# Edge sums of a graph kernel: two slots of edge attributes share one load of stationary columns

**Profile.** How to read it: one execution, slowest core, us unless ns; L and a number is a source line. 1 busy time by engine, 2 the same in 40 slices (tenths; PEclk the granted TensorE clock), 3 DMA queues, 4 the chain that set the end, 5 groups by cost and what they waited for, 6 DMA issues and landing times. The chain is left out here.

```text
span 1166.6 us, 21101 instructions
## 1 busy us (share of the span) xinstructions
PE 1052.0 (90%) x8433; PEld 655.3 (56%) x8433; DVE 711.7 (61%) x1415; ACT 368.6 (32%) x733; POOL 108.5 (9%) x125
## 2 busy tenths in 40 slices
PE   0259999999999997999999999998989998999993
PEld 0248988989999984545555444444434444444442
DVE  5798989899899853623433755544464554334434
ACT  2475667776676530200000110113320204200000
POOL 4122222232211110000000000000000000000001
PEclk9768988989898898999999999998989998999996
DMA  6325546546455338983685526665026665037740
GB/s 163 54 73 190 182 127 216 195 142 224 131 176 166 109 151 270 417 282 120 266 319 180 227 84 270 241 248 221 14 100 254 255 234 221 19 136 282 285 170 22
DMA packets 67310, 216.89 MB, mean 186 GB/s; under 512 B 32176, under 2 KB 45227, under 8 KB 53667
## 3 DMA queue, kind: packets, MB, share of 16 engines
q1 hardware_dynamic: 59188, 164.51, 39.7%
q0 software_dynamic: 8016, 50.95, 12.1%
HBM read 170.68 MB, written 44.74 MB: 185 GB/s over the span
## 5 line engine op out<-in xcount | busy, mean ns | idle before, releaser
L1325 PE MATMUL PM<-Aring,Xop 128*128 128x512 fp8e4 (+1 forms) x1960 | 399.8, 364 | 0.0
L1325 PEld LDWEIGHTS PM<-Aring,Xop 128*128 128x128 f16 x1960 | 181.7, 98 | 218.5 <-issue 18.7
L1850 ACT ACTIVATE F<-PH,bag 64x512 f32<-64x512 f32 (+1 forms) x39 | 25.5, 658 | 374.8 <-PE PH L1544 374.7
L1325 PE MATMUL PM<-Ares,Xop 128*128 128x512 fp8e4 x588 | 136.2, 386 | 2.9 <-ACT Xop L1889 1.4
L773 PE MATMUL PW<-Aring 128*128 128x52 fp8e4 (+3 forms) x2151 | 114.7, 216 | 18.3 <-ACT F L837 16.9
L773 PEld LDWEIGHTS PW<-Aring 128*128 128x128 fp8e4 x2151 | 110.5, 103 | 21.5 <-ACT F L837 18.5
L786 PE MATMUL PA<-Ares,ea 128*128 128x32 f16 x1867 | 112.3, 235 | 0.0
L786 PEld LDWEIGHTS PA<-Ares,ea 128*128 128x128 f16 x1867 | 108.4, 116 | 0.0
L1683 DVE TENSOR_SCALAR S<-PM 128x256 f32<-128x256 f32 (+1 forms) x75 | 31.3, 418 | 114.9 <-PE PM L1325 97.2
L1325 PEld LDWEIGHTS PM<-Ares,Xop 128*128 128x128 f16 x588 | 55.8, 99 | 70.5 <-issue 7.4
L837 ACT ACTIVATE F<-PW 128x392 uint16<-128x392 f32 x196 | 85.0, 508 | 6.0 <-PE PW L773 3.7
(11 more groups left out here) (154 smaller groups left out, 1159.8 us busy)
## 6 DMA issues: line engine op xcount, KB each, us to landing
Aring<-adj SPq DMA_DIRECT2D x72, 1568.0 KB, 9.8
adj<-Aring POOLq DMA_DIRECT2D x12, 1568.0 KB, 6.1
adj<-Xop POOLq DMA_DIRECT2D x12, 1568.0 KB, 6.6
Ares<-adj SPq DMA_DIRECT2D x6, 1568.0 KB, 22.0
rc<-ea_sum SPq DMA_DIRECT2D x36, 128.0 KB, 5.7
eaf<-in_erow SPq DMA_DIRECT2D x62, 51.0 KB
Aring<-adj SPq DMA_DIRECT2D x4, 784.0 KB, 4.4
rc<-rc_d SPq DMA_DIRECT2D x12, 256.0 KB, 10.3
```

The costliest lines, as they stand in the source:

```text
L1325: last = nc.tensor.matmul(o, x[:, h, :], rhs, start=h == 0, stop=h == NT - 1)
L1850: nc.scalar.activation(F[0:64, c:c + w], PH[b % 2][0:64, 0:w], ACT.Relu, bias=t["bag"][:, 4 + conv:5 + conv]).then_inc(s_hr, 1)
```

**Old kernel.**

| | before |
|---|---|
| median of 3 runs | 1168.31 us (1167.57 to 1171.08) |
| the profiled execution | 1168.37 us, span 1166.6 us |
| TensorE busy in the span | 1052.0 us (90%) |
| VectorE busy | 711.7 us (61%) |
| ScalarE busy | 368.6 us (32%) |
| mean granted clock of TensorE | 0.933 of full speed |

**Task.**

```python
m = jnp.concatenate([x[dst_f], x[src_f], ea_f], axis=1) @ W.T + b
agg = jax.ops.segment_sum(m, dst_f, num_segments=n)      # holds segment_sum(ea_f) @ W_ea.T
...
cnt = jax.ops.segment_sum(jnp.ones((src.shape[0], 1), x.dtype), dst, num_segments=n_nodes)
mean = agg / jnp.maximum(cnt, 1.0)
```

**Patch.** Two neighbouring slots lie in one group of 66 stationary columns: 32 of the even slot, 32 of the odd slot, and ones behind them. One matmul takes the group against the 64 interleaved one-hot columns of both slots. Even result columns hold the even slot's sums in rows 0 to 31, odd ones the odd slot's in rows 32 to 63; the count is in row 64. Where the two slots belong to different windows, or one column set has been begun and the other hasn't, the matmul is cut in two. ScalarE takes the result out in four copies, and GpSimd adds the odd part to the even one ahead of the store. Loaded rows have four places instead of three. VectorE subtracts the float16 part in place, and ScalarE scales the remainder behind its evacuations of the round (`low`).

```diff
+PJ[-1] += sum(PJ) % 2
+GW = 66
...
+RE = 4
+LANDED = [sum(16 * len(PIECES[c]) for c in range(i % RE, i + 1, RE)) for i in range(NCH)]
+def steps():
+    found, seen = [], {w: set() for w in range(NPW)}
+    for c in range(NCH):
+        slots = PSLOT[c * CH:c * CH + CH]
+        whole = []
+        for i, (w, j) in enumerate(slots):
+            if whole and whole[-1][0] == w and i % 2:
+                whole[-1][3] += 1
+            else:
+                whole.append([w, i // 2, i % 2, i % 2 + 1, j])
+        for i in range(len(whole) - 1):
+            (w, _, e, f, j), (w2, _, e2, f2, _) = whole[i:i + 2]
+            if w == w2 and j == 0 and f - e < 2 and f2 - e2 == 2:
+                whole[i], whole[i + 1] = whole[i + 1], whole[i]
+        cuts = []
+        for w, g, e0, e1, _ in whole:
+            e = e0
+            while e < e1:
+                f = e + 1
+                while f < e1 and (f in seen[w]) == (e in seen[w]):
+                    f += 1
+                cuts.append([w, g, e, f, not seen[w], False])
+                seen[w] |= set(range(e, f))
+                e = f
+        found.append(cuts)
...
-        eaf = sb("eaf", [128, 3, CH, 17])
-        eax = sb("eax", [128, 2, CH, 16])
+        eaf = sb("eaf", [128, RE, CH, 17])
+        odd = sb("odd", [33, 2, SW])
...
                         g.wait_ge(s_eas, st + 1)
+                        nc.gpsimd.tensor_tensor(eas[:, st % 2, 0:n], eas[:, st % 2, 0:n], odd[:, st % 2, 0:n],
+                                                ALU.add).then_inc(s_add, 1)
+                        g.wait_ge(s_add, st + 1)
...
                 v.wait_ge(s_hi, c + 1)
-                nc.vector.scalar_tensor_tensor(ea16[:, r, 0:n, 16:32], ea16[:, r, 0:n, 0:16], -LO, eax[:, c % 2, 0:n, :],
-                                               ALU.mult, ALU.add).then_inc(s_lo, 1)
+                x = eaf[:, c % RE, 0:n, 0:16].rearrange("p (g s) c -> p g s c", s=2)
+                nc.vector.tensor_tensor(x, x, part(r, n, 0), ALU.subtract).then_inc(s_rest, 1)
...
                     pe.wait_ge(s_lo, c + 1)
-                    n = min(CH, NPS - c * CH)
-                    for i in range(n):
-                        w, j = PSLOT[c * CH + i]
-                        st = w // 8
-                        if j == 0 and w % 8 == 0 and st >= 2:
+                    for w, j, e, f, start, stop in STEPS[c]:
+                        st, o = w // 8, w % 8 * 2 * PD
+                        if start and w % 8 == 0 and st >= 2:
                             pe.wait_ge(s_eas, st - 1)
-                        last = nc.tensor.matmul(PA[st % 2][:, w % 8 * PD:w % 8 * PD + PD],
-                                                ea_flat[:, c % 4, i * 33:i * 33 + 128], ohd[:, c % 4, :, i],
-                                                start=j == 0, stop=j == PJ[w] - 1)
+                        last = nc.tensor.matmul(
+                            PA[st % 2][:, o:o + 2 * PD].rearrange("p (d e) -> p d e", e=2)[:, :, e:f],
+                            ea_flat[:, c % 4, j * GW:j * GW + 128], ohd[:, c % 4, j, :, e:f], start=start, stop=stop)
...
-                if c >= 2:
-                    act.wait_ge(s_lo, c - 1)
-                nc.scalar.copy(ea16[:, r, 0:n, 0:16], eaf[:, c % 3, 0:n, 0:16])
-                nc.scalar.mul(eax[:, c % 2, 0:n, :], eaf[:, c % 3, 0:n, 0:16], LO).then_inc(s_hi, 1)
+                nc.scalar.copy(part(r, n, 0),
+                               eaf[:, c % RE, 0:n, 0:16].rearrange("p (g s) c -> p g s c", s=2)).then_inc(s_hi, 1)
+
+            def low(c):
+                n = min(CH, NPS - c * CH)
+                act.wait_ge(s_rest, c + 1)
+                nc.scalar.mul(part(c % 4, n, 16), eaf[:, c % RE, 0:n, 0:16].rearrange("p (g s) c -> p g s c", s=2),
+                              LO).then_inc(s_lo, 1)
...
-                nc.scalar.copy(eas[:, st % 2, 0:n], PA[st % 2][0:33, 0:n]).then_inc(s_eas, 1)
+                for e, to in enumerate([eas, odd]):
+                    of = PA[st % 2][:, 0:2 * n].rearrange("p (n e) -> p e n", e=2)[:, e]
+                    nc.scalar.copy(to[0:32, st % 2, 0:n], of[32 * e:32 * e + 32])
+                    last = nc.scalar.copy(to[32:33, st % 2, 0:n], of[64:65])
+                last.then_inc(s_eas, 1)
...
                     evacuate(g)
                     g += 1
+                for c in CHUNKS[h] if h < NH else []:
+                    low(c)
```

More of the change, by code:

```diff
@@ L180 @@
     PIECES.append(_p)
-LANDED = [sum(16 * len(PIECES[c]) for c in range(i % 3, i + 1, 3)) for i in range(NCH)]
+RE = 4
[25 more added lines that the diff above has]
+        found.append(cuts)
+    last = {cut[0]: cut for cuts in found for cut in cuts}
+    for cut in last.values():
+        cut[5] = True
+    return found
+STEPS = steps()
 CHUNKS = [range(max(0, h - 1) * NCH // (NH - 1), h * NCH // (NH - 1)) for h in range(NH)]
@@ L354, in build @@
         Bt = within(2, [128, 2, 128, 8], u16)
-        ohd = within(2, [128, 4, PD, CH], f16)
+        ohd = within(2, [128, 4, CH // 2, PD, 2], f16)
         pb = within(2, [128, NPS], i16)
@@ L365, in build, with part @@
         stage = [m["Xop"][1][:].rearrange("p a b -> p (a b)").bitcast(u16), m["Aring"][:, 1, 1, :].bitcast(u16)]
-        eaf = sb("eaf", [128, 3, CH, 17])
-        eax = sb("eax", [128, 2, CH, 16])
-        ea_flat = sb("ea16", [128, 4, CH * 33 + 95], f16)
-        ea16 = ea_flat[:, :, 0:CH * 33].rearrange("p g (k c) -> p g k c", c=33)
+        eaf = sb("eaf", [128, RE, CH, 17])
+        odd = sb("odd", [33, 2, SW])
+        ea_flat = sb("ea16", [128, 4, CH // 2 * GW + 62], f16)
+        def part(r, n, at):
+            x = ea_flat[:, r, 0:n // 2 * GW].rearrange("p (g k) -> p g k", k=GW)[:, :, 0:64]
+            return x.rearrange("p g (s c) -> p g s c", c=32)[:, :, :, at:at + 16]
         PW = [ps(f"PW{i}", [128, 512]) for i in range(RING)]
@@ L404, in build @@
         s_str = sem("s_str")
-        s_el = [sem(f"s_el{i}") for i in range(3)]
+        s_el = [sem(f"s_el{i}") for i in range(RE)]
         s_ones = sem("s_ones")
         s_hi = sem("s_hi")
+        s_rest = sem("s_rest")
         s_lo = sem("s_lo")
@@ L410, in build @@
         s_eas = sem("s_eas")
+        s_add = sem("s_add")
         s_xh = sem("s_xh")
@@ L475, in _ @@
                     sp.dma_start(here, there).then_inc(m["s_cl"], 16)
-                if c >= 3:
-                    sp.wait_ge(s_lo, c - 2)
+                if c >= RE:
+                    sp.wait_ge(s_lo, c - RE + 1)
                 for w, j0, j1, i in PIECES[c]:
                     src = ins["erow"][bass.ds(at[w], 128 * PJ[w]), :].rearrange("(p j) f -> p j f", j=PJ[w])
-                    sp.dma_start(eaf[:, c % 3, i:i + j1 - j0, :], src[:, j0:j1, :]).then_inc(s_el[c % 3], 16)
+                    sp.dma_start(eaf[:, c % RE, i:i + j1 - j0, :], src[:, j0:j1, :]).then_inc(s_el[c % RE], 16)
             sp.wait_ge(m["s_cr"], 4)
@@ L660, in attributes @@
                 r = c % 4
-                v.wait_ge(s_el[c % 3], LANDED[c])
+                v.wait_ge(s_el[c % RE], LANDED[c])
                 if c >= 4:
                     v.wait_ge(s_pp, c - 3)
-                own(nc.vector.tensor_tensor(vd[:, c % 2, 0:n], eaf[:, c % 3, 0:n, 16].bitcast(i32),
+                own(nc.vector.tensor_tensor(vd[:, c % 2, 0:n], eaf[:, c % RE, 0:n, 16].bitcast(i32),
                                             pb[:, c * CH:c * CH + n], ALU.subtract))
-                shape = [128, PD, CH // 2, 2]
+                shape = [128, CH // 2, PD, 2]
                 nc.vector.tensor_tensor(
-                    ohd[:, r].rearrange("p d (q e) -> p d q e", e=2),
-                    iop[:].rearrange("p d (o e) -> p d o e", o=1).broadcast_to(shape),
-                    vd[:, c % 2].rearrange("p (o q e) -> p o q e", o=1, e=2).broadcast_to(shape), ALU.is_equal)
+                    ohd[:, r], iop[:].rearrange("p d (o e) -> p o d e", o=1).broadcast_to(shape),
+                    vd[:, c % 2].rearrange("p (q o e) -> p q o e", o=1, e=2).broadcast_to(shape), ALU.is_equal)
                 v.wait_ge(s_hi, c + 1)
-                nc.vector.scalar_tensor_tensor(ea16[:, r, 0:n, 16:32], ea16[:, r, 0:n, 0:16], -LO, eax[:, c % 2, 0:n, :],
-                                               ALU.mult, ALU.add).then_inc(s_lo, 1)
+                x = eaf[:, c % RE, 0:n, 0:16].rearrange("p (g s) c -> p g s c", s=2)
+                nc.vector.tensor_tensor(x, x, part(r, n, 0), ALU.subtract).then_inc(s_rest, 1)
             nc.vector.memset(base[:, 0], 0x40)
@@ L821, in high @@
                 r = c % 4
-                act.wait_ge(s_el[c % 3], LANDED[c])
+                act.wait_ge(s_el[c % RE], LANDED[c])
                 if c >= 4:
                     act.wait_ge(s_pp, c - 3)
-                if c >= 2:
-                    act.wait_ge(s_lo, c - 1)
-                nc.scalar.copy(ea16[:, r, 0:n, 0:16], eaf[:, c % 3, 0:n, 0:16])
```

(3 more changed lines are left out.)

**After the run.** About level: a run takes 0.3% less time than it did.

| | before | after |
|---|---|---|
| median of 20 runs each, on one chip | 1167.68 us | 1165.22 us |
| ratio | | 0.997 (0.9957 to 0.9982) |
| span of the profiled execution | 1166.6 us | 1162.2 us |
| TensorE busy | 1052.0 us | 972.3 us |
| VectorE busy | 711.7 us | 727.4 us |

A forecast was written before the change was run, and what follows sets the result against it. TensorE was taken to set the pace in building the tables, with VectorE 7% behind limiting the gain. 14 + 3 - 1 = 16 us off gave 1152 us, range 1138 to 1167.

The forecast's parts named there:

- Its work keeps its size: VectorE in the tables: the one-hot compare only changes order, the 0.69 us remainder operation is swapped for one equally large.
- GpSimd's 25 short additions: Added work on GpSimd, listed as 25 short additions with no time charged in the sum.
- strongest way to the other side: Tables: extra copies delay evacuations and across-copies, additions slow VectorE 0.8 us a stage; ends at 1175 us; slower had 0.09.
- I take off 1 us: ScalarE's four copies per stage instead of one: 28 us over 25 stages, inside 98 us slack, charged 1 us.
- 14 us of its idle time between 100 and 400 us: VectorE stands behind TensorE and limits the gain: of its 22.1 idle us some 14 go.
- The wait for the scaled copy: VectorE in the tables no longer waits for ScalarE's scaled copy, 4.7 us.
- nothing from 50 to 100 us: Early tables: VectorE leads there, 43.3 busy us against TensorE's 29.3, so no gain.
- TensorE's saving: Edge sums: about 1100 steps of 1867 or more, some 750 times 60 ns, 45 us less on TensorE.
- 3 us at the end of the tables: Where VectorE has run out (23.2 busy of 50) and TensorE hasn't (47.7), another 3 us of sums go.
- The layers afterwards stay as they are: The layers behind the tables: no change expected.

The follow-up runs named there:

- run 16: Not a number but part of "the run 16 us faster": the changed kernel without GpSimd's 25 additions; 1149.92 us, ratio 0.9833.

**Why the prediction was wrong.**

**The main cause.** The kernel gained 0.3% and not the 1.4% forecast because the new additions on GpSimd hold VectorE up, which sets the pace once TensorE has less to do. With the 25 additions alone left out, the changed kernel took 1149.9 us against 1170.7 of before in the same batch (ratio 0.983, the change itself has 0.997): 16 us, good to about 3. With neither the additions nor the extra copies the kernel gained 2.2%, so the shared load itself gives more than was forecast. VectorE's busy time fell from 727.4 to 710.5 us, and its one-hot operation, up to 1766 ns long in the changed kernel, went back to 694 at most.

**"Its work keeps its size", and GpSimd's 25 short additions at no price.** This step failed. The operations kept their median durations (remainder 686 to 685 ns, one-hot 692 to 692), but 22 VectorE operations that met an addition were longer by 0.3 to 1.1 us, 0.77 on average, where an addition takes 0.74 (median): a 0.20 us compare took 1.31 us over an addition of 0.76 us. Put alone into the kernel before, the additions raised VectorE's busy time by 10.7 us (711.7 to 722.4) and the time by 0.35%. The prediction named this hold-up as its strongest way to the other side, 0.8 us a stage, and then left it out of the sum. Over 25 stages that is 20 us; 16 were measured. The Trainium skill, SBUF — State Buffer, section Who interferes with whom, states that a VectorE instruction with two SBUF inputs contends with a GpSimd instruction that reads SBUF, that the port pair they share is an exclusive lock, and that the order of issue decides who blocks. By that rule, the trace agrees in the main: 20 of the 22 stretched operations read two SBUF tensors, and the other two (L703, which unpacks the table, and L763, on the layers' weights) come at the end of the tables. Who issued first can't be read from the records. That the shared port is the mechanism was not isolated further; that the additions cause the stretching was, as it is gone without them and comes with them alone.

**The four copies, "I take off 1 us".** Mis-sized. They do lie inside ScalarE's slack (28 us of work were reckoned, and with one copy instead of four its busy time is 29.1 us less, 395.5 to 366.4), but they stand ahead of the float16 parts that VectorE waits for in the next round. Without the additions, going from four copies to one took the kernel from 1149.9 to 1143.9 us, 6.0 us, and VectorE's wait for the float16 part from 3.8 to 0.5 us. With the additions kept it was 8.5 us (ratio 0.990 to the change's 0.997), of which a part belongs to cheaper additions in that run. The wait for the scaled copy, 4.7 us, did go as forecast, but the wait for the float16 part (4.0 us) took its place. Slack in an engine's total is not slack at the place in its order where the work is put.

**VectorE limits the gain: 14 us of its idle time between 100 and 400 us, nothing from 50 to 100 us.** Right in kind, too low in size. With neither additions nor extra copies VectorE ended its part of the tables at 393.2 us instead of 416.1, 22.9 us earlier, because its idle time from 50 us on fell from 32.9 to 10.5 us at the same busy time (333.1 and 332.5). Between 50 and 100 us, where VectorE led with 43.3 busy us and nothing was forecast, its busy time still rose to 48.8 of 50 us after the change; it had been idle there too. (From 100 to 400 us it trailed TensorE by 17.0 us of 294.9, 6% and not the 7% that the prediction reads.) An engine that leads by its busy share is not yet one without idle time to give.

**TensorE's saving.** About 1100 steps were forecast and 1001 came, out of 1867. The edge sums' busy time fell by 70.0 us (112.3 to 42.3), not 45, because each step became shorter as well (below); the other 10 of TensorE's 80 us lie in other groups and weren't followed up. It made no difference, since TensorE no longer sets the pace: between 100 and 400 us it is busy 233 of 300 us.

**3 us at the end of the tables.** Missed. From VectorE's last remainder to the layers' first product it takes 26.0 us instead of 22.2. TensorE ends there earlier, but the last sums go through eight copies (two stages) and two additions, and the layers start behind them: the last addition ends at 437.7 us, the first product starts at 438.9. With neither additions nor extra copies the stretch is 22.4 us.

**"The layers afterwards stay as they are".** Their instructions did, their time in the profiled executions didn't. They start 0.6 us later than before and take 723.3 us instead of 728.3, so the 4.4 us by which the profiled span is shorter all lie in the layers and none in the tables. The first layer's first loads from DRAM are used 1.9 us earlier (448.6 instead of 450.5 us), perhaps because the tables' last stores are issued 2.2 us earlier or less, and from 450 to 500 us the mean granted clock is 0.90 instead of 0.86. Neither was tested as a cause. The kernel before with the additions alone took 729.5 us for the layers, the three runs on the changed kernel 722.5 to 726.6; how much of this belongs to the change stays open.

**What to carry to other kernels.**

When the engine that sets the pace is relieved, look at what the relief adds to the engine behind it, and to everything that engine waits for: here 80 us of busy time were taken off TensorE, while GpSimd's small additions cost 16 us and ScalarE's copies about 6, both mostly through VectorE. A short GpSimd operation that reads SBUF is to be priced at about its own duration (here 0.77 us for 0.74) wherever VectorE has no slack. A long wait on an engine with spare time (50.8 us of TensorE for ScalarE in the run 16 us faster) names its neighbour in the round, not the bottleneck; equal medians with larger maxima are the sign of a hold-up.

**What the runs showed of the hardware.**

Two things had not been expected. The record of a held-up VectorE operation begins, in 16 of 22 cases, before that of the addition that holds it (271.45 and 271.65 us), and its duration holds the wait: it reads as a slow operation with no idle time, and no view of VectorE's waits names GpSimd. Three of the additions are long themselves (1.0 to 1.9 us instead of 0.74), so GpSimd is held up too.

And a matmul of 64 moving columns follows the one before it sooner than one of 32 did. The weight load of the edge sums, all records, and one run of matmuls of the edge sums from the timeline, before and after:

```profile
L786 PEld LDWEIGHTS PA<-Ares,ea x1867: 95/116/128, 59.1 to 435.7; 128*128 128x128 f16 x187
433.32 2.63 PE L786 MATMUL PA<-Ares,ea 128*128 128x32 f16 x43
```

```profile
L831 PEld LDWEIGHTS PA<-Ares,ea x1001: 95/98/152, 59.0 to 431.8; 128*128 128x128 f16 x167
431.07 0.98 PE L831 MATMUL PA<-Ares,ea 128*128 128x32 f16 x28
```

Its median went from 116 to 98 ns, and the busy time for each matmul from 60 ns (112.3 us by 1867) to 42 ns (42.3 us by 1001). The 42 is a mixture. At a granted clock of 1.0 (2.4 GHz) the matmuls of the changed kernel start 29 ns apart (median), at 0.5 (1.2 GHz) 53 ns apart; those of before start 57 and 58 ns apart. So the halved distance shows at the full clock alone.

Three things changed at once: groups of columns begin every 132 bytes instead of every 66, the moving columns lie closer together than the 64 bytes of before, and there are twice as many. The last is not the cause: single slots are left in the changed kernel, with 32 moving columns, and they too follow at 29 ns (the run shown, at a granted clock of 1.00, mixes both sizes under the form of its first one). Which of the other two it was wasn't tested, since TensorE no longer sets the time there.
